# Transformer layer with conditioned attention: the stretch behind the last head put in another order

## The diff under test

The output computed is the same; the order of the engines' lists, the banks and the size of the final stores differ.

- ScalarE runs `normalise_x2(0)` ahead of `copy_ctxT(2)`; `deviation_x2(1)` comes before `copy_ctxT(3)`.
- The transposes of groups 0 and 1 use banks 4 and 5. `project(2)` writes banks 7 and 6, `project(3)` banks 4 and 5; `down(0, 0)` now waits for all sums of `project(3)`, where it waited for those of `project(2)`.
- VectorE does both `add_proj(1, ...)` ahead of `split_ctxT(2)`.
- The first two sigmoids and the first two gates of sequence 0 go ahead of `copy_hT(1)` and `split_hT(1)`, and `copy_hT` stages in slots 2 and 3 of `unsplit`. The activation that asks for the sigmoid table comes behind `normalise_x2(1)` and writes a tile of its own.
- The results are stored by two tiles (256 KB) and not by four (512 KB).

```diff
@@ -898,6 +898,7 @@
         b_2 = sb("b_2", [P, D])[:, :]
         stats3, mean_var3 = sb("stats3", [P, B * T, 6]), sb("mean_var3", [P, B * T, 2])
         rstd3, shift3 = sb("rstd3", [P, B * T]), sb("shift3", [P, B * T])
+        warm = sb("warm", [P, 2])
         gated_hi, gated_lo = zip(gated_0, gated_1)
         hT_hi, hT_lo = zip(hT_0, hT_1)
 
@@ -923,13 +924,13 @@
         UP_BANKS = 4
         EXACT = ((0, 0), (0, 1), (1, 0))
 
-        def proj_bank(g, i):
-
-            return (4, 5, 7, 6)[2 * g + i]
+        def proj_bank(k, i):
+
+            return (4, 5, 7, 6, 7, 6, 4, 5)[2 * k + i]
 
         def xn_bank(k, c):
 
-            return (0, 6, 0, 2)[k] + c
+            return (4, 4, 0, 2)[k] + c
 
         def of_batch(tensor, b, first, n):
 
@@ -948,10 +949,12 @@
             sp.dma_start(b_2, as_row("b2", D)).then_inc(rows_in, 16)
             with sp.Fori(0, B) as b:
                 for g in range(NG):
-                    sp.wait_ge(y_ready, 2 + 2 * NG * b + 2 * g + 2)
-                    sp.dma_start(out[b, g * GN:(g + 1) * GN, :].rearrange("(c p) d -> p c d", p=P),
-                                 of_batch(x2, b, g * GT, GT)).then_inc(stored, 16)
-            sp.wait_ge(stored, 16 * B * NG)
+                    for i in range(2):
+                        sp.wait_ge(y_ready, 2 + 2 * NG * b + 2 * g + i + 1)
+                        first = g * GT + 2 * i
+                        sp.dma_start(out[b, first * P:(first + 2) * P, :].rearrange("(c p) d -> p c d", p=P),
+                                     of_batch(x2, b, first, 2)).then_inc(stored, 16)
+            sp.wait_ge(stored, 16 * B * NG * 2)
 
         @block.gpsimd
         def _(pool):
@@ -1014,7 +1017,7 @@
                     i = DC * (k % NG) + c
                     if k > 0:
                         act.wait_ge(hT_split, DC * (k - 1) + c + 1)
-                    for dst in (unsplit[:, c, :], hT_hi[k // NG][:, i, :]):
+                    for dst in (unsplit[:, 2 + c, :], hT_hi[k // NG][:, i, :]):
                         last = act.activation(dst, banks[:, xn_bank(k, c), :], ACT.Identity,
                                               scale=g_2[:, c:c + 1], bias=beta_2[:, c:c + 1])
                     last.then_inc(hT_saved, 1)
@@ -1022,20 +1025,27 @@
             def split_weight(hi, w):
                 act.activation(hi[:, :, :], w[:, :, :], ACT.Copy).then_inc(w_hi_ready, 1)
 
-            def activate(b):
-                for n in range(NG * FC + 1):
-
-                    done = FC * NG * b + n
+            def sigmoid(b, n):
+
+                done = FC * NG * b + n
+                act.wait_ge(up_ready, done + 1)
+                act.wait_ge(gated_ready, UP_BANKS + done - 2 + 1)
+                act.activation(sig[:, n % 2, :], banks[:, n % UP_BANKS, :], ACT.Sigmoid, scale=1.702,
+                               bias=b_1s[:, n % FC:n % FC + 1]).then_inc(sig_ready, 1)
+
+            def high_part(b, n):
+
+                g, f = divmod(n, FC)
+                act.wait_ge(gated_ready, UP_BANKS + FC * NG * b + n + 1)
+                act.activation(gated_hi[g][:, f, :], unsplit[:, f % STAGED, :], ACT.Copy)\
+                   .then_inc(gated_hi_ready, 1)
+
+            def activate(b, first=0):
+                for n in range(first, NG * FC + 1):
                     if n < NG * FC:
-                        act.wait_ge(up_ready, done + 1)
-                        act.wait_ge(gated_ready, UP_BANKS + done - 2 + 1)
-                        act.activation(sig[:, n % 2, :], banks[:, n % UP_BANKS, :], ACT.Sigmoid, scale=1.702,
-                                       bias=b_1s[:, n % FC:n % FC + 1]).then_inc(sig_ready, 1)
+                        sigmoid(b, n)
                     if n > 0:
-                        g, f = divmod(n - 1, FC)
-                        act.wait_ge(gated_ready, UP_BANKS + done)
-                        act.activation(gated_hi[g][:, f, :], unsplit[:, f % STAGED, :], ACT.Copy)\
-                           .then_inc(gated_hi_ready, 1)
+                        high_part(b, n - 1)
 
             act.sem_inc(sig_ready, 2)
             split_weight(w_2_hi, w_2)
@@ -1045,21 +1055,24 @@
             save_raw(act, U - 1)
             act.activation(sig[:, 1, 0:1], ident[:, 0:1], ACT.Sqrt)
             deviation_x2(0)
+            normalise_x2(0)
             copy_ctxT(2)
-            normalise_x2(0)
             copy_hT(0)
+            deviation_x2(1)
             copy_ctxT(3)
-            deviation_x2(1)
-            act.activation(sig[:, 0, 0:1], ident[:, 0:1], ACT.Sigmoid)
             normalise_x2(1)
+            act.activation(warm[:, 0:1], ident[:, 0:1], ACT.Sigmoid)
+            act.wait_ge(b_1s_ready, 1)
+            sigmoid(0, 0)
+            sigmoid(0, 1)
             copy_hT(1)
-            act.wait_ge(b_1s_ready, 1)
-            activate(0)
+            high_part(0, 0)
+            activate(0, 2)
             deviation_x2(2)
             deviation_x2(3)
             normalise_x2(2)
             normalise_x2(3)
-            act.activation(sig[:, 0, 0:1], ident[:, 0:1], ACT.Sigmoid)
+            act.activation(warm[:, 1:2], ident[:, 0:1], ACT.Sigmoid)
             act.wait_ge(gated_split, STAGED + NG * FC)
             copy_hT(2)
             copy_hT(3)
@@ -1089,7 +1102,7 @@
                 dve.wait_ge(proj_ready, 2 * k + i + 1)
                 pair = x2[:, b, g * GT + 2 * i:g * GT + 2 * i + 2, :]
                 nc.vector.tensor_tensor(
-                    pair, banks[:, proj_bank(g, i), :].rearrange("p (c d) -> p c d", c=2), pair,
+                    pair, banks[:, proj_bank(k, i), :].rearrange("p (c d) -> p c d", c=2), pair,
                     ALU.add).then_inc(x2_ready, 1)
                 dve.wait_ge(x2_ready, 4 + 2 * k + i + 1)
                 for c in range(2):
@@ -1122,13 +1135,13 @@
                 for c in range(DC):
                     i = DC * (k % NG) + c
                     dve.wait_ge(hT_saved, DC * k + c + 1)
-                    nc.vector.tensor_tensor(hT_lo[k // NG][:, i, :], unsplit[:, c, :],
+                    nc.vector.tensor_tensor(hT_lo[k // NG][:, i, :], unsplit[:, 2 + c, :],
                                             hT_hi[k // NG][:, i, :].bitcast(F32), ALU.subtract)\
                       .then_inc(hT_split, 1)
 
-            def gate(b, g, late_sums):
-
-                for f in range(FC):
+            def gate(b, g, late_sums, first=0, end=FC):
+
+                for f in range(first, end):
                     n = FC * NG * b + FC * g + f
                     dve.wait_ge(gated_split, n + 1)
                     dve.wait_ge(sig_ready, 2 + n + 1)
@@ -1156,16 +1169,17 @@
             add_proj(0, 1)
             variance_x2(0)
             shift_x2(0)
-            split_ctxT(2)
             for i in range(2):
                 add_proj(1, i)
+            split_ctxT(2)
             variance_x2(1)
             split_hT(0)
             shift_x2(1)
             split_ctxT(3)
+            gate(0, 0, (), end=2)
             split_hT(1)
             dve.wait_ge(hT_split, DC * NG)
-            gate(0, 0, (3, 6))
+            gate(0, 0, (3, 6), first=2)
             gate(0, 1, (3, 6))
             variance_x2(2)
             variance_x2(3)
@@ -1187,13 +1201,13 @@
                 g = k % NG
                 pe.wait_ge(ctxT_lo_ready, DC * k + DC)
                 for i in halves:
-                    pe.wait_ge(x2_ready, 2 * k + i + 1)
+                    pe.wait_ge(x2_ready, 4 + 2 * (NG - 1) + i + 1 if k == NG else 1)
                     for j in range(2):
                         t = 2 * i + j
                         for n, (left, right) in enumerate(EXACT):
                             for kc in range(DC):
                                 last = nc.tensor.matmul(
-                                    banks[:, proj_bank(g, i), j * D:(j + 1) * D],
+                                    banks[:, proj_bank(k, i), j * D:(j + 1) * D],
                                     (ctxT_hi, ctxT_lo)[left][:, DC * g + kc, t * P:(t + 1) * P],
                                     (w_o_hi, w_o_lo)[right][:, kc, :],
                                     start=(n == 0 and kc == 0), stop=(n == len(EXACT) - 1 and kc == DC - 1))
@@ -1246,12 +1260,12 @@
             project(1, (1,))
             transpose_ctx(pe, 2)
             transpose_ctx(pe, 3)
-            pe.wait_ge(ctxT_lo_ready, DC * 3)
+            pe.wait_ge(x2_ready, 4 + 2)
             transpose_xn(0)
             project(2)
             pe.wait_ge(w_1_split, 1)
             up(0, 0, range(2))
-            pe.wait_ge(x2_ready, 4 + 2 * NG)
+            pe.wait_ge(hT_saved, DC)
             transpose_xn(1)
             pe.wait_ge(ctxT_lo_ready, DC * GROUPS)
             up(0, 0, range(2, FC))
@@ -1259,7 +1273,7 @@
             project(3)
             up(0, 1)
             pe.wait_ge(w_2_split, 1)
-            pe.wait_ge(x2_ready, 4 + 2 * (NG + 1))
+            pe.wait_ge(x2_ready, 4 + 2 * GROUPS)
             down(0, 0)
```

## The computation

```python
scale, shift = split(silu(sin_emb(timestep)) @ W_ada + b_ada)
x = ln(src) * (1 + scale) + shift
q, k, v = heads(x @ Wq + bq), heads(x @ Wk + bk), heads(x @ Wv + bv)
scores = einsum("bhqd,bhkd->bhqk", q / 4, k) + attention_bias    # (2, 16, 1024, 1024)
probs = softmax(where(src_mask, -inf, scores))
ctx = einsum("bhqk,bhkd->bhqd", probs, v)                        # to (2, 1024, 256)
x = x + (ctx @ Wo + bo)                                          # called x2 in the kernel
h = ln(x) * g2 + beta2
u = h @ W1 + b1
return x + ((u * sigmoid(1.702 * u)) @ W2 + b2)
```

## The kernel as it stood

| | us |
|---|---|
| median of 3 runs | 709.53 |
| profiled execution: its time | 708.99 |
| profiled execution: its span | 707.1 |
| TensorE busy, whole span | 663.7 (94%) |
| TensorE busy in 596 to 600 | 1.66 of 4.00 |
| TensorE busy in 612 to 616 | 2.36 of 4.00 |
| granted TensorE clock in 596 to 600, 600 to 604, 604 to 608 | 0.98, 0.59, 1.00 |
| granted TensorE clock, whole span | 0.989 |

### Profiler output for the unedited kernel

One profiled execution on the slowest core, in us unless ns is written; L12 is line 12 of the kernel. 1 busy time (PEld: TensorE's weight loads), 2 busy tenths in 40 slices (PEclk: granted clock), 3 DMA queues, 4 the chain that ended last, 5 costly groups with the idle time before them and its releaser, 6 DMA issues. The chain is left out here.

```text
span 707.1 us, 17358 instructions
## 1 busy us (share of the span) xinstructions
PE 663.7 (94%) x5576; PEld 471.6 (67%) x5640; DVE 547.1 (77%) x1005; ACT 578.2 (82%) x825; POOL 558.8 (79%) x290
## 2 busy tenths in 40 slices
PE   3889899999999999999999999999999998899997
PEld 1444566666666666666666666666666667789897
DVE  6885878888888888888888888888888876576431
ACT  2678788998998999989999999989989986877550
POOL 2326989998989989998999999999899945283590
PEclk9899999999999999999999999999999999999999
DMA  7896698999888889988898898998988960000001
GB/s 246 294 353 218 213 372 279 292 317 297 304 297 296 292 299 291 304 298 294 303 306 295 291 313 280 301 313 304 306 284 294 298 192 1 1 0 32 30 1 60
DMA packets 68301, 172.58 MB, mean 244 GB/s; under 512 B 9265, under 2 KB 26161, under 8 KB 68273
## 3 DMA queue, kind: packets, MB, share of 16 engines
q1 hardware_dynamic: 66160, 164.86, 69.9%
q10 hardware_dynamic: 1152, 4.19, 1.6%
q0 software_dynamic: 960, 3.15, 1.3%
HBM read 161.69 MB, written 10.49 MB: 243 GB/s over the span
## 5 line engine op out<-in xcount | busy, mean ns | idle before, releaser
L677 POOL TENSOR_TENSOR ring<-ring,neg_mask 128x1024 f32<-128x1024 f32 x224 | 472.8, 2150 | 31.6 <-DMA ring<-in_bias 31.5
L716 DVE CUSTOM_DVE_ANT_0 ring<-banks,ring 128x1024 f32<-128x1024 f32 x256 | 312.4, 1221 | 69.7 <-issue 57.2
L758 ACT ACTIVATE ring<-ring,neg_max 128x1024 f32<-128x1024 f32 x256 | 294.9, 1152 | 37.2 <-DVE neg_max L716 30.1
L818 PEld LDWEIGHTS banks<-ident,ring 128*128 128x128 f32 x2048 | 236.1, 140 | 66.5 <-DVE big L734 16.1
L818 PE MATMUL banks<-ident,ring 128*128 128x128 f32 x2048 | 268.4, 274 | 4.3 <-DVE big L734 1.4
L779 ACT ACTIVATE big<-banks 128x512 f32<-128x512 f32 x320 | 182.1, 590 | 11.7 <-PE banks L818 11.7
L807 PE MATMUL banks<-k_st,q_st 128*128 128x512 bf16 x479 | 145.8, 380 | 7.6 <-issue 3.0
L831 PE MATMUL banks<-big,v_st 128*32 128x256 f32 x2048 | 136.4, 385 | 0.0
L734 DVE COPY big<-banks 128x512 f32<-128x512 f32 x192 | 131.1, 683 | 2.0 <-PE banks L818 2.0
L831 PEld LDWEIGHTS banks<-big,v_st 128*32 128x32 f32 x2048 | 53.7, 109 | 43.5 <-issue 21.0
L807 PEld LDWEIGHTS banks<-k_st,q_st 128*128 128x128 bf16 x512 | 42.4, 98 | 50.7 <-DVE neg_max L716 35.8
(11 more groups left out here) (127 smaller groups left out, 537.6 us busy)
## 6 DMA issues: line engine op xcount, KB each, us to landing
ring<-in_bias SPq DMA_DIRECT2D x248, 512.0 KB, 4.6
q_st<-q_parts SPq DMA_DIRECT2D x64, 96.0 KB, 3.9
ring<-in_bias ACTq DMA_DIRECT2D x8, 512.0 KB, 6.8
k_st<-k_parts SPq DMA_DIRECT2D x64, 64.0 KB, 3.7
k_st<-k_parts SPq DMA_DIRECT2D x32, 96.0 KB, 3.7
ctx_all<-in_x SPq DMA_DIRECT2D x2, 1024.0 KB, 9.4
big<-in_mask SPq DMA_DIRECT2D x2, 1024.0 KB, 14.3
w<-in_W POOLq DMA_DIRECT2D x2, 1024.0 KB, 7.0
```

The costliest lines, as they stand in the source:

```text
L677: pool.tensor_tensor(ring[:, t, :], ring[:, t, :], neg_mask[:, bass.ds(u // H, 1), t, :].rearrange("p o k -> p (o k)"), ALU.add).then_inc( ...
L716: nc.vector.tensor_tensor_reduce(out=ring[:, t, :], in0=banks[:, s:s + 2, :].rearrange("p b n -> p (b n)"), in1=ring[:, t, :], scale=-1.0, ...
L758: act.activation(ring[:, t, :], ring[:, t, :], ACT.Exp, scale=-1.0, bias=neg_max[:, parity, t:t + 1]).then_inc(probs_ready, 1)
L818: last = nc.tensor.transpose(banks[:, pt_bank(half, t), k * P:(k + 1) * P], ring[:, t, kt * P:(kt + 1) * P], ident[:, :])
```

## On the chip

The edit hardly moved the run time (-0.39%).

The changed kernel takes 706.38 us (median of 5 runs, 705.32 to 708.41); the kernel before took 709.60 us in the 5 runs beside it. The ratio is 0.9961, 95% interval 0.9945 to 0.9977. The profiled execution's span went from 707.1 to 704.5 us.

The account below looks back on a forecast made before the run. TensorE was taken to bound the tail, except for gaps behind the last head, waiting on the ScalarE-VectorE hand-over. 709.5 - 3.5 + 1.2 - 0.8 = 706.4, stated as 706.6 us, range 705.4 to 708.2.

Parts of the forecast that it names:

- The first gap: Behind the last head: first transposes near 597.8 instead of 599.31, second projection from near 600.0 to 602.9 instead of 604.5.
- if the clock now holds: Second projection of the sequence: condition for ending near 602.9, the granted clock having fallen to 0.59 for 600 to 604.
- The strongest rival: Old kernel, first gap filled: restored clock carries the gain, projection takes 2.9 us, time falls 1.3 us or more; no chance given.
- The early sigmoids: Up product: no gap at blocks four and five, block six near 613.0, end 615.9 instead of 619.5; gain 3.5 us.
- 0.2 us of reserve: Whole forecast: 706.6 us stated instead of the summed 706.4, as a hand-over may come later than drawn.
- The table load: ScalarE, behind the second normalisation ending at 605.3: the load and two sigmoids reach 608.2.
- The give-back: First down product: it now needs the last projection sum, which ran 633.60 to 634.28; new stall of about 1.2 us.
- The store: End of the kernel: half of the 512 KB store saves an estimated 0.8 us.
- The sum: Whole kernel: 709.5 - 3.5 + 1.2 - 0.8 = 706.4 us, stated as 706.6.
- Later stages stay back to back: TensorE behind the first down product: later stages run without gaps and keep the net shift.
- The way to be slower: Clock falls behind new stall and first gap, 1.3 us each; delayed copies shrink lead to 1 us; about 711.2; slower 0.03.

## Afterwards

### Why the prediction was right

The forecast was 706.6 us with a range of 705.4 to 708.2; measured were 706.38 us, and the ratio to before, 0.9961 (0.9945 to 0.9977), is clear of no change.

**Main cause.** TensorE waited on hand-overs between ScalarE and VectorE, and the new order makes those that it waits for earlier. Counted from the last transposes of the last head, the last projection starts 4.19 us sooner (23.35 against 27.54). Two parts of the reordering carry it. With the first normalisation put back behind the context copies on ScalarE, and the split of these copies back ahead of the two sums on VectorE, that projection started 2.15 us later and the kernel took 707.62 us; a slower clock (0.90 and 0.68 in 596 to 600 and 600 to 604) is part of this price. With the first two sigmoids and gates alone put back behind the copies of the second group, it started 1.50 us later and the kernel took 707.51 us. These prices are read from one profile each; the medians of both lie 1.1 to 1.2 us above 706.38, with intervals that overlap its own. The 0.54 us left over (4.19 - 2.15 - 1.50) is what the two bring only together, or comes from the banks and the table load's place; these weren't separated.

**The first gap.** Foreseen: first transposes at 597.8, the projection from 600.0 to 602.9. Moved back by the 1.02 us that the heads ran longer in the profile after, they came at 597.89, and the projection ran from 599.92 to 603.06 (its end in the kernel before was 604.77, where the forecast had 604.5). The second gap that these times leave between them was there, 0.96 us. The step "if the clock now holds" held in this profile: 1.00 where it had been 0.59. It isn't assured. In a profile of the same order with only a later wait changed, the clock fell to 0.60, the projection took 4.63 us against 3.14 in the kernel after, and the last projection started 1.02 us later. The Trainium skill, "TensorE: Matmul & The Clock Gate", Part 1, says that how many slow matmuls one and the same kernel shows at its start differs from run to run; here the like is seen in the middle of a kernel, 1.00 in three profiles and 0.60 in a fourth.

**The strongest rival.** That the restored clock, and not the order, brings the gain falls: with the idle time of the old kernel filled by transposes of the identity and nothing moved, the clock was 1.00 and the last projection started only 0.35 us sooner (708.93 us, ratio 0.9992, 0.9978 to 1.0005). The other way round it comes out alike: in the profile of the new order in which the clock fell to 0.60, the last projection still started 3.17 us sooner than in the kernel before (24.37 against 27.54) with its 0.59. So the order is worth 3.2 us of the 4.19 with the clock low in both, and 3.8 us with it held in both (27.19 against 23.35); the clock adds the rest. In the old order the slow projection was beside the sequence of steps that TensorE ended up waiting for, ScalarE's; in the new one it is part of that sequence, so that a fall costs 1.02 us.

**The early sigmoids.** Foreseen: no gap ahead of blocks four and five of the up product (counted from zero), block six at 613.0, blocks done at 615.9, 3.5 us of gain. Measured, on the same scale: no gap ahead of four and five, 0.15 us ahead of six at 612.30, blocks done at 615.3. The direction and the sequence of waits were right; this term was sized 0.7 us too small. It had been added from whole durations, one after another, but consecutive rows of an engine overlap: the two sigmoids, priced at 0.69 each, took 1.25 together, and the second normalisation started at 602.83, not at 603.3. The 0.2 us of reserve that the forecast added for a later hand-over pointed the wrong way.

**The table load.** It was moved behind the second normalisation, where it lies on the way to the first sigmoid. From its start to that of the first sigmoid it took 1.41 us (605.95 to 607.36), beside the 1.48 that had been reckoned with. The Trainium skill, "ScalarE: Activation LUTs", section "What ACT_TABLE_LOAD costs", gives 1283 ns for the load, which the trace shows (1.28), and another 1.38 us of drain, which it does not: the load began 0.02 us behind the last normalisation, and the next activation 0.02 us behind the load. Here the measurement decides.

**The give-back.** Foreseen 1.2 us of new stall ahead of the first down product, from its old start to the end of the last projection's second sum. In the same terms, from where its first matmul would have started without a gap, it was 1.28 us (4.19 - 2.91): 1.11 us in which TensorE was idle, and 0.17 us in which its first matmul would have overlapped the product ahead. Its cause is shown: with the one wait for both sums split into one for each half, the stall was 0, and the kernel took 704.64 us, ratio 0.9932 (0.9911 to 0.9954). A small term was missing: the product behind the stall took 11.75 us from its first matmul to its end, against 11.68 in the kernel before and 11.67 with the wait split, some 0.06 us more given back.

**The store.** Foreseen 0.8 us; measured 0.77 in the time from the last sum to the end (3.42 against 4.19), and 0.83 when stores by four tiles were put back (4.25). This is the traces' number; the runs with the large stores put back (706.77 us, ratio 0.9959) do not show it. The Trainium skill, "DMA: Bandwidth & Descriptors", section "Anatomy of one DMA", splits a transfer issued by GpSimd into a fixed part and one that grows with the bytes; the landings of these stores, which SyncE issues, agree in kind, 3.0 us for 512 KB and 2.1 for 256 KB, so that half the bytes saved about a third of the time.

**The sum.** 4.19 - 1.28 - 0.06 + 0.77 = 3.62 us, against 3.1 in the forecast. The medians moved by 3.22. That the forecast's sum, 706.4, and the median, 706.38, meet so closely is luck: inside the tail the misses (0.7 too little gained, 0.14 too little given back) cancel only in part, and the heads' end, which lay anywhere from 591.62 to 593.56 in eight profiles, varies by more than either. "Later stages stay back to back" held: from the end of the first down product to the last sum it was 58.1 us in both kernels.

**The way to be slower.** It asked for a clock that falls behind the first gap and behind the new stall, at 1.3 us each, and for late copies behind the early sigmoids, with 711.2 us as the end; its own terms add up to 711.5 (709.5 - 1.0 + 1.2 - 0.8 + 2.6). Of it only the fall behind the first gap was seen, in the one profile named above, for 1.02 us. Behind the new stall the clock was 1.00 in all five profiles that have the stall, and the copies started at 607.48 on the scale of the old profile, where they had started at 609.40.

### What to carry to other kernels

Where the busiest engine has gaps, look at which order the two engines beside it take their independent pieces in, and put first what frees the busy engine; here no work was removed at all. When a buffer is moved, price the wait that moves with it, and wait for each half's own buffer: here one wait for both cost 1.3 us, a third of the 4.19 us that the reordering had won. Count stages from a marker just ahead of the change, since the part that was not touched can shift by more than the effect.

### What was not expected of the hardware

- The granted clock differed between profiles whose order of work was the same up to there. Behind two gaps of about 0.95 us it was 1.00 in 600 to 604 in three profiles and 0.60 in a fourth, where the 24 matmuls of the projection took 4.63 us and not 3.14.
- A low clock can cost little (0.35 us, when the slow projection runs beside the steps that TensorE ends up waiting for) or 1.02 us (when it is one of them), for about the same slowed work.
- An idle time of 1.11 us ahead of a product cost 1.34 us. The first matmul lost the 0.17 us by which it would have overlapped the product ahead, and the product took 11.75 us from there, against 11.68, although the clock was 1.00.
